# Layer 2's queries in three fp16 passes in place of fp32 matmuls

## The edit

Layer 2's folded matrices are scaled by 256 and split on GpSimd into two fp16 halves, Ahi and Alo, by way of one staging tile `afold`. Layer 2's normalised latents are split as well: ScalarE writes hThi and VectorE hTlo, where ScalarE alone wrote fp32 latents before. A layer-2 query head is then three fp16 matmuls in place of one fp32 matmul. The copies out of `side` divide by 256. Layer 1's queries stay as they are. The staging tile makes the fold copies 5, 6 and 7 wait for the split before them.

```diff
+ASCALE = 256.0
+SPLIT_FOLDS = range(4, 8)
-SPLIT = {e: n for n, e in enumerate([e for e in TIMELINE if e[0] in ("Q", "X")])}
+SPLIT = {e: n for n, e in enumerate([e for e in TIMELINE if e[0] in ("Q", "X") or e[0] == "T" and e[2] == PRE_L1])}
...
-        Amat = sb("Amat", [P, sum(HEADS), C])
+        Amat = sb("Amat", [P, HEADS[0], C])
+        Ahi = sb("Ahi", [P, HEADS[1], C], F16)
+        Alo = sb("Alo", [P, HEADS[1], C], F16)
+        afold = sb("afold", [P, GROUP, C])
...
+            elif layer:
+                dst, scale = afold[:, :, :], DH ** -0.5 * ASCALE
...
+            def a_split(n):                                     # GpSimd, at folds 4 to 7
+                h0 = (n - SPLIT_FOLDS.start) // 2 * 8 + n % 2
+                heads = slice(h0, h0 + 7, 2)
+                pool.wait_ge(S["piece_done"], PIECE["fold", n] + 1)
+                plink(g_.tensor_copy(Ahi[:, heads, :], afold[:, :, :]))
+                g_.tensor_tensor(Alo[:, heads, :], afold[:, :, :], Ahi[:, heads, :], ALU.subtract).then_inc(S["a_split"], 1)
...
                 elif kind == "Q":                               # TensorE
+                    if not job.lat:
+                        pe.wait_ge(S["a_split"], 2 if e[2] < 2 else 4)
+                    toks = slice(job.batch * NQ, (job.batch + 1) * NQ)
                     for s in range(GROUP):
-                        last = mm(side[:, s * NQ:(s + 1) * NQ], Amat[:, job.head0 + e[2] * GROUP + s, :],
-                                  latT(job.batch), start=True, stop=True)
+                        out, h = side[:, s * NQ:(s + 1) * NQ], e[2] * GROUP + s
+                        if job.lat:
+                            last = mm(out, Amat[:, h, :], latT(job.batch), start=True, stop=True)
+                        else:
+                            mm(out, Ahi[:, h, :], hThi[:, toks], start=True, stop=False)
+                            mm(out, Ahi[:, h, :], hTlo[:, toks], start=False, stop=False)
+                            last = mm(out, Alo[:, h, :], hThi[:, toks], start=False, stop=True)
...
                 if kind == "Q":                                 # ScalarE
-                    fn(QThi[:, JOBS[e[1]].batch, qcols(e[2])], side[:, 0:GROUP * NQ], ACT.Copy).then_inc(S["piece_hi"], 1)
+                    job = JOBS[e[1]]
+                    fn(QThi[:, job.batch, qcols(e[2])], side[:, 0:GROUP * NQ], ACT.Copy,
+                       scale=1.0 if job.lat else 1.0 / ASCALE).then_inc(S["piece_hi"], 1)
...
+                elif kind == "T" and e[2] == PRE_L1:
+                    fn(hThi[:, e[1] * NQ:(e[1] + 1) * NQ], side[:, 0:NQ], ACT.Copy).then_inc(S["piece_hi"], 1)
...
                 elif kind == "fold":
                     act.wait_ge(S["gates_tanh"], 1)
+                    if e[1] in SPLIT_FOLDS[1:]:
+                        act.wait_ge(S["a_split"], e[1] - SPLIT_FOLDS.start)
...
                 elif kind == "Q":                               # VectorE
+                    if job.lat:
+                        last = v.tensor_tensor(lo, side[:, 0:GROUP * NQ], hi, ALU.subtract)
+                    else:
+                        last = v.scalar_tensor_tensor(out=lo, in0=side[:, 0:GROUP * NQ], scalar=1.0 / ASCALE, in1=hi,
+                                                      op0=ALU.mult, op1=ALU.subtract)
+                elif kind == "T":
+                    toks = slice(e[1] * NQ, (e[1] + 1) * NQ)
+                    last = v.tensor_tensor(hTlo[:, toks], side[:, 0:NQ], hThi[:, toks], ALU.subtract)
```

More of the change, by code:

```diff
@@ L321, in flamingo_core @@
             pad_ready ident_ready zeros_ready dve_chain pool_chain gates_tanh fold_ready fold_done
-            var_ready rstd_ready ctx_var ctx_rstd normed normed_first normed_b1 xq_ready piece_ready piece_hi piece_done
+            var_ready rstd_ready ctx_var ctx_rstd normed normed_first normed_b1 a_split xq_ready piece_ready piece_hi piece_done
             lat_shift_ready xt_turned xt_hi nmr_ready xt_ready lat_split rows_turned0 rows_turned1 x_rows xt_done0 xt_done1
@@ L341, in fold_members @@
             left, right = (base + 2 * blocks, base + 3 * blocks) if of_m else (base, base + blocks)
-            dst = (Mmat if of_m else Amat)[:, HEADS[0] * layer + h0:HEADS[0] * layer + h0 + 7:2, :]
-            scale = gt[:, layer:layer + 1] if of_m else DH ** -0.5
+            if of_m:
+                dst, scale = Mmat[:, HEADS[0] * layer + h0:HEADS[0] * layer + h0 + 7:2, :], gt[:, layer:layer + 1]
+            elif layer:
+                dst, scale = afold[:, :, :], DH ** -0.5 * ASCALE
+            else:
+                dst, scale = Amat[:, h0:h0 + 7:2, :], DH ** -0.5
             heads = range(h0, h0 + 8, 2)
@@ L489, in h_lo @@
                                  ALU.subtract).then_inc(S["h_split"], 1)
+            def a_split(n):
[4 more added lines that the diff above has]
+                g_.tensor_tensor(Alo[:, heads, :], afold[:, :, :], Ahi[:, heads, :], ALU.subtract).then_inc(S["a_split"], 1)
             def event(e):
-                if e[0] == "stats":
+                if e[0] == "fold" and e[1] in SPLIT_FOLDS:
+                    a_split(e[1])
+                elif e[0] == "stats":
                     power(POWER[e], slice(e[1], e[1] + 1))
@@ L972, in piece @@
                 kind, p = e[0], PIECE[e]
-                if kind in ("T", "fold", "W"):
+                if kind in ("fold", "W") or kind == "T" and e[2] != PRE_L1:
                     return
-                if kind in ("Q", "X"):
+                if kind in ("Q", "X", "T"):
                     dve.wait_ge(S["piece_hi"], SPLIT[e] + 1)
@@ L981, in piece @@
                 elif kind == "Q":
-                    b = JOBS[e[1]].batch
-                    last = v.tensor_tensor(QTlo[:, b, qcols(e[2])], side[:, 0:GROUP * NQ], QThi[:, b, qcols(e[2])], ALU.subtract)
+                    job, cols = JOBS[e[1]], qcols(e[2])
+                    hi, lo = (w[:, job.batch, cols] for w in (QThi, QTlo))
+                    if job.lat:
+                        last = v.tensor_tensor(lo, side[:, 0:GROUP * NQ], hi, ALU.subtract)
+                    else:
+                        last = v.scalar_tensor_tensor(out=lo, in0=side[:, 0:GROUP * NQ], scalar=1.0 / ASCALE, in1=hi,
[3 more added lines that the diff above has]
+                    last = v.tensor_tensor(hTlo[:, toks], side[:, 0:NQ], hThi[:, toks], ALU.subtract)
                 elif kind == "O":
```

## What the kernel has to compute

```python
x = x + tanh(g_xattn[0]) * L0_xattn(ctx, layernorm(x), ...)      # layer 1: 8 heads
x = x + tanh(g_ffn[0])   * L0_ffn(layernorm(x), ...)
x = x + tanh(g_xattn[1]) * L1_xattn(layernorm(x), ctx, ...)      # layer 2: 16 heads
x = x + tanh(g_ffn[1])   * L1_ffn(layernorm(x), ...)             # 8 experts

def L1_xattn(x, context, Wq, Wk, Wv, Wo, bo):                    # x (16,100,128), context (16,1444,128)
    q, k, v = heads(x @ Wq.T), heads(context @ Wk.T), heads(context @ Wv.T)   # 16 heads of 64
    sim = einsum('bihd,bjhd->bhij', q, k) * 64 ** -0.5
    out = einsum('bhij,bjhd->bihd', softmax(sim), v)
    return merge(out) @ Wo.T + bo
```

## The kernel as it stood

| | before |
|---|---|
| time, median of 2 runs | 294.52 us (293.95 to 295.09) |
| time of the profiled execution | 290.33 us |
| its span, slowest core | 288.6 us (other cores from 283.3) |
| PE busy | 250.3 us (87%) |
| DVE busy | 219.7 us (76%) |
| ACT busy | 183.8 us (64%) |
| POOL busy | 122.4 us (42%) |
| mean granted TensorE clock of that core | 0.957 |

### Profiler output for the unedited kernel

How to read it: one execution, slowest core, us unless ns; L and a number is a source line. 1 busy time by engine, 2 the same in 40 slices (tenths; PEclk the granted TensorE clock), 3 DMA queues, 4 the chain that set the end, 5 groups by cost and what they waited for, 6 DMA issues and landing times.

```text
span 288.6 us, 7120 instructions; the slowest of 8 cores (283.3 to 288.6 us)
## 1 busy us (share of the span) xinstructions
PE 250.3 (87%) x2838; PEld 195.2 (68%) x2838; DVE 219.7 (76%) x423; ACT 183.8 (64%) x329; POOL 122.4 (42%) x153
## 2 busy tenths in 40 slices
PE   6694889999997349997999899999799998899994
PEld 5573467777865317775777566778566667899883
DVE  3767999868897506798989658777869995559994
ACT  1547668877874515766767576683657778347683
POOL 6414540000559052185965442836686150023543
PEclk9779799999999958999999999999799999999999
DMA  7999789999999993779999999999999999300000
GB/s 190 311 306 173 155 190 169 147 179 161 201 205 226 137 209 71 147 103 247 188 207 217 246 197 190 211 192 170 212 185 235 185 199 178 46 2 2 3 3 14
DMA packets 139898, 47.70 MB, mean 165 GB/s; under 512 B 134942, under 2 KB 135514, under 8 KB 139738
## 3 DMA queue, kind: packets, MB, share of 16 engines
q1 hardware_dynamic: 135594, 38.96, 75.7%
q10 hardware_dynamic: 4272, 8.30, 12.1%
HBM read 13.56 MB, written 0.10 MB: 47 GB/s over the span
## 4 chain that ended last, share of the span: by engine, by line
PE 33%; DVE 22%; DMA 14%; issue 13%; ACT 8%; SPq 5%; POOL 3%; ACTq 1%; POOLq 0%; DVEq 0%
DMA pt_first<-Plo 9%; DVE Plo L1051 9%; PE banks L617 4%; PE banks L639 4%; PE banks L619 4%; PE banks L618 4%; PE banks L641 3%; PE banks L640 3%; SPq L403 3%; PE banks L543 3%; DMA first_raw<-in_ctx_main 3%; PE banks L583 3%; PE banks L574 2%; DMA pt_first<-Phi 2%; ACT Phi L826 2%
## 5 line engine op out<-in xcount | busy, mean ns | idle before, releaser
L826 ACT ACTIVATE Phi<-prob,rinv 128x1444 f16<-128x1444 f32 (+3 forms) x40 | 61.1, 1527 | 25.4 <-DVE rinv L1064 17.6
L842 ACT ACTIVATE prob<-banks,negm 128x772 f32<-128x772 f32 (+3 forms) x54 | 63.0, 1169 | 20.6 <-DVE negm L1078 12.0
L1051 DVE SCALAR_TENSOR_TENSOR Plo<-prob,rinv,Phi 128x1444 f16<-128x1444 f32 (+3 forms) x40 | 75.4, 1885 | 0.2
L1078 DVE TENSOR_REDUCE negm<-banks 128x1 f32<-128x1444 f32 (+1 forms) x26 | 43.1, 1659 | 28.6 <-PE banks L619 28.5
L639 PE MATMUL banks<-pt_first,Xhi 128*128 128x128 f16 (+3 forms) x334 | 55.8, 215 | 5.0 <-DMA pt_first<-Plo 5.0
L617 PE MATMUL banks<-XThi,QThi 128*128 128x512 f16 (+4 forms) x134 | 49.0, 366 | 10.9 <-issue 8.8
L641 PE MATMUL banks<-pt_first,Xlo 128*128 128x128 f16 (+3 forms) x334 | 55.5, 214 | 0.0
L640 PE MATMUL banks<-pt_first,Xhi 128*128 128x128 f16 (+3 forms) x334 | 55.5, 214 | 0.0
L619 PE MATMUL banks<-XThi,QTlo 128*128 128x512 f16 (+4 forms) x134 | 48.5, 362 | 0.0
L618 PE MATMUL banks<-XTlo,QThi 128*128 128x512 f16 (+4 forms) x134 | 48.4, 362 | 0.0
L639 PEld LDWEIGHTS banks<-pt_first,Xhi 128*128 128x128 f16 (+1 forms) x334 | 32.1, 98 | 10.0 <-issue 4.7
(11 more groups left out here) (154 smaller groups left out, 553.3 us busy)
## 6 DMA issues: line engine op xcount, KB each, us to landing
wraw<-in_experts ACTq DMA_DIRECT2D x24, 256.0 KB, 4.1
wraw<-in_folds SPq DMA_DIRECT2D x1, 2048.0 KB, 16.1
first_raw<-in_ctx_main ACTq DMA_DIRECT2D x2, 704.0 KB
wraw<-in_folds SPq DMA_DIRECT2D x2, 512.0 KB, 8.4
rest_params<-in_rest_params SPq DMA_DIRECT2D x1, 708.0 KB, 17.1
space<-in_ctx_main SPq DMA_DIRECT2D x1, 704.0 KB
first_raw<-in_ctx_main ACTq DMA_DIRECT2D x2, 256.0 KB, 5.4
pt_first<-Phi SPq DMA_TRANSPOSE x27, 4.4
```

What stands on the lines that cost most here:

```text
L826: fn(Phi[:r, h, 0:keys], prob[:r, h, 0:keys], ACT.Copy, scale=rinv[:r, h:h + 1]).then_inc(S["hi_ready"], 1)
L842: fn(prob[:r, h, key:key + width], flat[:r, base:base + width], ACT.Exp, bias=negm[:r, h:h + 1], accum_out=lsum[:r, h, part:part + 1]).the ...
L1051: v.scalar_tensor_tensor(out=Plo[:r, h, cols], in0=prob[:r, h, cols], scalar=rinv[:r, h:h + 1], in1=Phi[:r, h, cols], op0=ALU.mult, op1=AL ...
L1078: v.reduce_max(negm[:r, h:h + 1], scores, AX.X, negate=True).then_inc(S["negm_ready"], 1)
```

## Forecast, written ahead of the run

Layer 2 was taken as bound by nearly level TensorE and VectorE at query groups, by DMA transposes elsewhere. A 2.0 us gain less 0.8 us cost made 1.2 us faster: 293.3 us, range 290.8 to 295.8 us.

## Measured

The kernel now needs 1.1% more time.

The kernel with the change takes 296.59 us (median of 11 runs, 294.47 to 308.79) beside 293.02 us for the kernel before (10 runs, 291.34 to 312.97). The ratio is 1.0112 with a 95% interval of 1.0063 to 1.0161: about 1.1% slower.

A forecast was written before the change was run, and what follows sets the result against it.

The forecast's parts named there:

- A group of four query heads shrinks from 1.06 to 0.53 us of TensorE: Layer-2 query groups: 12 fp16 matmuls replace 8 fp32 instructions, freeing 0.5 to 0.6 us a group, 4.3 us in all.
- 2.0 us of that lie on the path: 0.6 for the second group and 0.45 for each of three others: Layer 2: first group gains nothing, second 0.6 us, three TensorE-bound groups 0.45 us each; the rest end in transpose waits.
- VectorE's idle 0.48 us before a maximum: Layer 2 at 145.56 us: VectorE waits 0.48 us for TensorE, so a shorter TensorE step pays only until VectorE binds.
- 0.8 us of cost: about 0.4 on ScalarE, waiting for a split, and two subtractions on VectorE of 0.3 us each: Third fold's copy waits perhaps 0.4 us for the second's split; VectorE's two subtractions take about 0.3 us more; 0.8 charged.
- Slower, if the splits hold up layer 1 and the saving goes into waits: Layer-1 splits delay ScalarE and VectorE 0.7 us each, TensorE's saving becomes transpose waits: about 297 us; no separate chance given.

## Afterwards

### Why the prediction was wrong

I had forecast a time 1.2 us shorter; the kernel came out 1.1% slower, about 3.3 us. The main cause of the measured time is that the change makes TensorE's program 72 instructions longer. TensorE's instructions are fetched in blocks of 16 KB over the same DMA engines as the transposes of the probabilities, one fetch in about 12 us of layer 2. A fetch that meets transposes stops them for about 1.2 us (1.1 to 1.2 in three places). Moved by 72 instructions, one fetch stops the transposes between tiles 22 and 23, and another the last ones, which TensorE waits for.

Stretches of the run are told here by the tiles: each of the 40 tiles has one low half of its probabilities, made on VectorE, and a stretch goes from the start of one low half to the start of another. The kernel before with nothing but 72 useless instructions in TensorE's long pause (between tiles 12 and 13, ahead of layer 2's first scores) shows the same loss: 7.87 us between the low halves of tiles 22 and 23 (change 7.90, before 6.48) and 44.38 to 44.75 us after the last low half (change 44.63, before 43.35). The two stretches are 2.7 of the 2.9 us by which the mean span grew. With 184 useless instructions added to the change there, so that with its own 72 its program is a whole block of 256 longer, the last stretch was 43.42 to 43.43 us again, and tiles 22 to 23 took 6.45 and 7.05 us. Filled in the same way, with 256 useless instructions, the kernel before took 43.38 to 43.41 us and 6.30 and 6.46 us. Over layer 2, a group of eight or more long transpose packets (over 0.5 us, where the median is 0.02) stands beside 43 of 96 fetches before and 43 to 46 of 96 in the filled kernels, but beside 65 of 96 in the change and 67 and 68 of 88 in the kernel before with 72 more.

From the end of the pause to the end, the filled kernels with the change took 176.6 and 177.3 us, the change alone 178.2, and the kernels before with 72 more 179.0 and 179.3. So moving the fetches is shown to cost the two stretches. What is left of the change is nil to 1.3 us slower than the equally filled kernels before (176.6 and 176.0). The cores of each filled kernel with the change lie 5 to 6 us apart in this stretch, so that remainder isn't settled; nor is why all filled kernels took 0.9 to 1.8 us more between tiles 23 and 39 than before.

The steps of the prediction, one by one:

- **A group of four query heads shrinks from 1.06 to 0.53 us of TensorE.** Right: twelve starts 0.045 us apart make 0.53 us. Eight groups give back 4.3 us of TensorE's time.
- **2.0 us of that lie on the path: 0.6 for the second group and 0.45 for each of three others.** This step failed. The second group lies in the pause, which took 14.54 us after and 14.47 before; before, the cores lie 2.8 us apart there, so 0.6 us could not be seen, and no gain was. For the others, in the equally filled pairs, from tile 13 to 22, the change was 0.4 us faster in one (45.48 for 45.87) and 0.2 us slower in the other (45.89 for 45.67). The single steps show how it goes: tile 15 to 16 takes 4.83 us instead of 5.17, and tile 16 to 17 takes 4.70 instead of 4.40. TensorE finishes its scores 0.34 us sooner, and then stands for a copy by ScalarE, which comes after the exponential and so after VectorE's maximum; 0.09 us are left of the gain. My evidence for the gain was VectorE's idle 0.48 us before a maximum, between tiles 19 and 20. At that place the filled kernels with the change did gain 0.42 us (4.49 for 4.91), but between tiles 21 and 22 they took 5.01 and 4.88 us, and the filled kernels before 4.32 and 4.62. An idle time bounds what one step can earn, and says nothing of the steps behind it.
- **0.8 us of cost: about 0.4 on ScalarE, waiting for a split, and two subtractions on VectorE of 0.3 us each.** Mostly nothing: tiles 3 to 10, where the four splits on GpSimd run, took 37.49 us before and after, though a cast took up to 1.63 us instead of 0.61. Of the subtractions 0.17 us showed at the first, between tiles 10 and 11 (6.94 us for 6.77), and 0.13 at the second, between tiles 17 and 18 (6.23 for 6.10).
- **Slower, if the splits hold up layer 1 and the saving goes into waits.** I gave 297 us for it, near what was measured, but that is luck: its first half is refuted by the 37.49 us, and it knew nothing of the fetches. Its second half, that TensorE's saving goes into waits, came true for the most part.
- **The term that was missing, put at nothing without a reason:** the length of the program, worth 2.7 us here in the two stretches. The sum counted durations and waits of instructions; what the instructions themselves take on the DMA engines was in none of its terms, although the page before lists them as a queue of their own, with 22 packets.

The instruction queue is small on the page, 0.5% of the DMA engines' time, and it acts through what it stops. The 5,676 matmuls and weight loads of the page before are 258 to each of its 22 fetches, and 256 useless instructions more brought the fetches at tiles 22 and 39 back to where they had been. The Trainium skill, Runtime: NRT & Kernel Launch, section Instruction fetch mechanics, says the same of the block: 16 KiB, 256 instructions, fetched over a DMA queue of the sequencer. It calls the cost of crossing a block mostly hidden. Here it isn't hidden from the transposes: after tile 39, on core 3, the fetch was a packet of 0.92 us, and the transposes stood 1.1 us. The Trainium skill, DMA: Bandwidth & Descriptors, section Queues, rings and completion order, says that a DMA engine takes its queues in turn and changes only at the end of a packet. By that rule a packet of 16 KB holds up its own engine. The trace shows the fetch as one packet of 0.92 us, with 19 long packets of transposes beside it, but not which engine carried which. The stop begins 0.6 us into the fetch and ends 0.7 to 0.8 us after it; by what means all transposes come to stand is open.

### What to carry to other kernels

- Where transposes by DMA pace a kernel, count the instructions that a change adds to or takes from the longest program, and look where the fetches fall before and after. A loss in a stretch that the change doesn't touch, on all cores, is a sign of it.
- To tell such a shift from the change's own cost, put as many useless instructions into the kernel before, in a pause. An instruction of empty waits is dear (0.12 us here), and every filling lengthened the pause, so compare stretches behind it rather than whole times.
- An engine's idle time before an instruction is the most that a shorter neighbour can earn, not what it will earn. See what waits next.

### What the runs showed of the hardware

- A 16 KB fetch of instructions that meets transposes stopped them for 1.1 to 1.2 us in three places measured, beside packets of 0.92 to 1.1 us. The 16 fetches of the change at tiles 22 and 39 (two on each core) have 15 to 26 packets of transposes over 0.5 us long beside them, the longest of each 1.2 to 1.7 us. Smaller fetches do it too: in the kernel before, layer 2 has 16 groups of eight or more such packets away from any 16 KB fetch, and 15 of them stand beside an 8 KB fetch on another queue of instructions.
- A satisfied wait on TensorE isn't free. The kernel before with 256 instructions of two such waits each had a pause of 33.90 us, the change with 184 one of 25.20: 8.7 us for 72 instructions, 0.12 us each.
- After a wait of 2.1 us for the last transposes TensorE's granted clock was 0.56 to 0.59, near the lower level of 1.2 GHz, over 4 us. It fell on one more core, after 1.9 us, and stayed at 1.00 on six, four of which had waited 2.1 to 2.3 us: the length of such a wait alone did not decide it.
